# Binary convolution of a MetaFormer block: five passes over two planes of signs in place of six over one

### What is the reference?

```python
def conv_branch(x, gamma, beta_bn, W, b):            # called with layernorm over channels of x
    xn = batchnorm(x) * gamma + beta_bn
    m = mean(abs(xn), axis=channels)
    xb = sign(xn)
    alpha = sum(abs(W), (1, 2, 3)) / (Cin * 3 * 3)
    y = conv3x3(xb, sign(W), pad=1) + b
    return relu(y * box3x3(m) * alpha)

x = x + conv_branch(ln_c(x), ...)
t = tokens(x)                                         # one token of 64 values for each pixel
t = t + moe(ln_t(t), ...)                             # 8 experts, top 2, gelu
```

### What was edited?

`xs` gets a second plane for each image and pair. On an image's own half of the partitions plane 1 is a copy of plane 0; on the other half it holds the signs moved one row down and one column to the left against plane 0. A pass over plane 1 so takes two taps of image row 2 that lie side by side (6 and 7), and tap 8 is left for a fifth pass. Each of the four transfers writes both planes, reading its source twice. To make room in SBUF, five tiles that only the first pass uses (`stats`, `p1_pick`, `pct`, `cw_sign`, `pcs`) become parts of `cbc`.

```diff
-PASSES = 6
+PASSES = 5
+WIDE = W + 2
+PLANE = (H + 2) * WIDE
...
-        xs = sb("xs", [128, 2, 2, H + 2, W + 2], BF16)
+        xs = sb("xs", [128, 2, 2, 2, H + 2, W + 2], BF16)
...
+        early = cbc[:, :, :, :, :].rearrange("p b m i n -> p (b m i n)")
+        stats = early[:, 0:TOTAL * 6].rearrange("p (g s) -> p g s", s=6)
+        p1_pick = early[0:P1_ROWS, 1024:1280].bitcast(BF16).rearrange("p (q n) -> p q n", q=NQ)
...
-                    for half, row in ((rows, ROWS * k + 1), (other, ROWS * k)):
-                        sp.dma_start(xs[half, p.r, i, row:row + ROWS, :], sg[rows, b, :, :]).then_inc(shifted[b], 16)
+                    above = xs[other, p.r, i, 0, ROWS * k:ROWS * (k + 1), :].rearrange("p r c -> p (r c)")
+                    both = bass.AP(above.tensor, above.offset, [above.ap[0], [PLANE + WIDE - 1, 2], [1, ROWS * WIDE]])
+                    for dst in (both, xs[rows, p.r, i, :, ROWS * k + 1:ROWS * (k + 1) + 1, :].rearrange(
+                            "p a r c -> p a (r c)")):
+                        sp.dma_start(dst, sg[rows, b, :, :].rearrange("p r c -> p (r c)").unsqueeze(1).broadcast_to(
+                            [C, 2, ROWS * WIDE])).then_inc(shifted[b], 16)
...
                 for t in range(PASSES):
-                    dy, dx = 2 * (t // 3), t % 3
+                    plane, dy, dx = ((0, 0, 0), (0, 0, 1), (0, 0, 2), (1, 2, 0), (0, 2, 2))[t]
                     for i in range(2):
                         mm = pe.matmul(y_b[i * C:(i + 1) * C, :CH].rearrange("p (r c) -> p r c", c=W), cw_pass[:, i, t, :],
-                                       xs[:, p.r, i, ROWS * k + dy:ROWS * k + dy + ROWS, dx:dx + W],
+                                       xs[:, p.r, i, plane, ROWS * k + dy:ROWS * k + dy + ROWS, dx:dx + W],
                                        start=(t == 0), stop=(t == PASSES - 1))
...
-                    for dst, first in ((cw_pass[rows, d, 0:3, :], 0), (cw_pass[rows, d, 3:6, :], 6),
-                                       (cw_pass[rows, 1 - d, 0:3, :], 3)):
-                        nc.vector.tensor_copy(dst, taps[:, first:first + 3, :]).then_inc(taps_ready, 1)
+                    for dst, src in ((cw_pass[rows, d, 0:3, :], taps[:, 0:3, :]),
+                                     (cw_pass[rows, 1 - d, 0:3, :], taps[:, 3:6, :]),
+                                     (cw_pass[rows, d, 3, :], taps[:, 6, :]),
+                                     (cw_pass[rows, 1 - d, 3, :], taps[:, 7, :]),
+                                     (cw_pass[rows, d, 4, :], taps[:, 8, :])):
+                        nc.vector.tensor_copy(dst, src).then_inc(taps_ready, 1)
```

More of the change, by code:

```diff
@@ L202, in metaformer_block @@
         spread = sb("spread", [KP, QUAD + 2 * 128], BF16)
-        p1_pick = sb("p1_pick", [P1_ROWS, NQ, 128], BF16)
         rank = sb("rank", [TP, NT * 2, NE])
@@ L211, in metaformer_block @@
         b2s = sb("b2s", [KP, 2, 2, C], BF16)
-        cw_sign = sb("cw_sign", [C, TAPS, 2, C], BF16)
         cw_pass = sb("cw_pass", [128, 2, PASSES, C], BF16)
@@ L215, in metaformer_block @@
         GAMMA, BNBETA, CB, ALPHA, ALPHAB, MU, DEV, VARC, RS, TMP, SCL, SFT = range(12)
-        stats = sb("stats", [128, TOTAL, 6])
         mv = sb("mv", [128, 2])
@@ L233, in metaformer_block @@
         ob = sb("ob", [128, 2, CH])
+        early = cbc[:, :, :, :, :].rearrange("p b m i n -> p (b m i n)")
+        stats = early[:, 0:TOTAL * 6].rearrange("p (g s) -> p g s", s=6)
+        p1_pick = early[0:P1_ROWS, 1024:1280].bitcast(BF16).rearrange("p (q n) -> p q n", q=NQ)
+        pct = early[0:P1_ROWS, 1280:1728].bitcast(BF16).rearrange("p (a n) -> p a n", a=2)
+        cw_sign = early[0:C, 1792:2368].bitcast(BF16).rearrange("p (t d o) -> p t d o", t=TAPS, d=2)
+        pcs = early[0:TP, 2560:2560 + NT * P1_ROWS].bitcast(BF16).rearrange("p (a t r) -> p a t r", a=2, t=NT)
         p_stat = yr
@@ L247, in metaformer_block @@
         prl = sb("prl", [TP, 2 * NT * NQ])
-        pcs = sb("pcs", [TP, 2, NT, P1_ROWS], BF16)
-        pct = sb("pct", [P1_ROWS, 2, CH], BF16)
         mt = sb("mt", [TP, 2, NTP + 2, 2])
@@ L287, in metaformer_block @@
         misc_bf = misc_b[:, :].bitcast(BF16)
-        x2_b = xs[:, 0, :, :, :].rearrange("p i r c -> p (i r c)").bitcast(F32)[:, 0:PIX]
+        x2_b = xs[:, 0, :, :, :, :].rearrange("p i a r c -> p (i a r c)").bitcast(F32)[:, 0:PIX]
         stat_t = misc_b[0:TP, 0:NT * STAT].rearrange("p (t r) -> p t r", t=NT)
@@ L580, in p1_var_turn @@
                 if p.first() and a == 1:
-                    pe.wait_ge(taps_ready, 6)
+                    pe.wait_ge(taps_ready, 10)
                 to_pixels(bank[6 + a], p_stat[0:QUAD * len(P1_GROUP[a]), a, :]).then_inc(p_var_t, 1)
@@ L951, in _ @@
             nc.vector.memset(c15[:], 1.5)
-            nc.vector.memset(pcs[:], 0.0)
+            nc.vector.memset(pcs, 0.0)
             nc.vector.memset(cw_pass[:], 0.0)
@@ L1084, in _ @@
             nc.vector.bn_aggr(mv[:], stats[:].rearrange("p g s -> p (g s)")).then_inc(bn_dve, 1)
-            signs_of = xs[:, :, :, :, :].rearrange("p a i r c -> p (a i) r c")
+            signs_of = xs[:, :, :, :, :, :].rearrange("p b i a r c -> p (b i a) r c")
             for edge in (signs_of[:, :, 0:1, :], signs_of[:, :, H:H + 2, :], signs_of[:, :, 1:H, 0:W + 2:W + 1]):
```

### What did one profiled run look like?

How to read it: one execution, slowest core, us unless ns; L and a number is a source line. 1 busy time by engine, 2 the same in 40 slices (tenths; PEclk the granted TensorE clock), 3 DMA queues, 4 the chain that set the end, 5 groups by cost and what they waited for, 6 DMA issues and landing times.

```text
span 1642.5 us, 41461 instructions
## 1 busy us (share of the span) xinstructions
PE 1530.0 (93%) x9461; PEld 595.4 (36%) x9461; DVE 1388.4 (85%) x4535; ACT 1036.0 (63%) x1663; POOL 675.0 (41%) x2180
## 2 busy tenths in 40 slices
PE   5999957879999999999989998999999999999998
PEld 1333312324333333333333333333333333333332
DVE  2888880489999999899989997899899999999995
ACT  4666635657666667666766665666666666655554
POOL 1444420554444444444434443444444444444410
PEclk7999975979999999999999999999999999999999
DMA  5788845458888888878888887888878888776676
GB/s 138 244 261 257 257 170 139 135 154 247 253 248 245 234 246 244 238 232 247 242 219 240 243 247 207 232 246 248 224 235 243 248 244 242 215 209 201 194 210 181
DMA packets 165389, 367.86 MB, mean 224 GB/s; under 512 B 33552, under 2 KB 136320, under 8 KB 165152
## 3 DMA queue, kind: packets, MB, share of 16 engines
q1 hardware_dynamic: 164128, 364.63, 76.4%
q10 hardware_dynamic: 1024, 0.61, 0.1%
HBM read 283.92 MB, written 54.59 MB: 206 GB/s over the span
## 4 chain that ended last, share of the span: by engine, by line
PE 68%; issue 11%; DVE 8%; POOL 6%; DMA 3%; SPq 3%; ACT 1%; POOLq 1%; DVEq 0%; ACTq 0%
PE z L764 20%; PE bank L778 18%; PE bank L691 7%; PE bank L530 5%; PE bank L728 5%; PE bank L545 4%; PE bank L537 3%; DMA c_scratch<-stat 2%; PE bank L775 2%; DVE hs L1197 2%; PE z L530 1%; POOL rtz L1351 1%; POOL rtz L1352 1%; PE bank L747 1%; POOL rtz L1350 1%
## 5 line engine op out<-in xcount | busy, mean ns | idle before, releaser
L924 ACT ACTIVATE z<-z,b1s 128x896 f32<-128x896 f32 x448 | 422.0, 978 | 113.2 <-PE z L764 113.1
L1197 DVE TENSOR_TENSOR hs<-z,cbc 128x896 f32<-128x896 f32 x448 | 466.4, 1082 | 19.4 <-ACT z L924 7.4
L764 PE MATMUL z<-u,w1s 64*128 64x448 f32 x1792 | 406.0, 571 | 5.2 <-DVE hs L1197 5.1
L778 PE MATMUL bank<-hs,w2s 128*64 128x448 f32 x1792 | 405.8, 553 | 0.0
L764 PEld LDWEIGHTS z<-u,w1s 64*128 64x128 f32 x1792 | 155.0, 188 | 196.9 <-issue 119.7
L1389 POOL COPY cs<-cs 112x192 bf16<-112x192 bf16 x112 | 39.1, 349 | 391.2 <-DVE cs L1277 391.2
L904 ACT ACTIVATE stat<-bank 128x448 f32<-128x448 f32 x109 | 59.3, 544 | 192.1 <-PE bank L530 192.1
L778 PEld LDWEIGHTS bank<-hs,w2s 128*64 128x64 f32 x1792 | 110.7, 136 | 153.6 <-issue 128.3
L1350 POOL TENSOR_TENSOR rtz<-rt 112x8 f32<-112x8 f32 x336 | 67.4, 200 | 212.8 <-DVE rt L1178 195.2
L691 PE MATMUL bank<-xs,cw_pass 128*64 128x448 bf16 x1344 | 151.7, 361 | 0.0
L1397 POOL TENSOR_TENSOR x1t<-yr,xin 128x448 f32<-128x448 f32 x112 | 127.3, 1137 | 48.5 <-POOL rt L1353 35.4
(11 more groups left out here) (147 smaller groups left out, 2603.0 us busy)
## 6 DMA issues: line engine op xcount, KB each, us to landing
cbc<-c_scratch SPq DMA_DIRECT2D x224, 448.0 KB, 4.6
cbc<-c_scratch SPq DMA_DIRECT2D x448, 224.0 KB, 5.9
xin<-in_x_dram SPq DMA_DIRECT2D x168, 224.0 KB, 5.7
xs<-sg SPq DMA_DIRECT2D x448, 58.0 KB, 3.0
v_scratch<-x1t SPq DMA_DIRECT2D x112, 224.0 KB, 2.9
vt<-v_scratch SPq DMA_DIRECT2D x112, 224.0 KB, 6.0
out_dram<-ob SPq DMA_DIRECT2D x112, 224.0 KB, 5.0
xs<-in_x_dram SPq DMA_DIRECT2D x56, 224.0 KB, 3.5
```

Of the source, the lines that this page charges most:

```text
L764: pe.matmul(bank[2 * (m % 2) + i][:, :CH], w1s[rows, m * 128:(m + 1) * 128], u[rows, k, :], start=True, stop=True).then_inc(z_ps, 1)
L778: mm = pe.matmul(rows[i], w2s[:, m, :], hs[:, m, i, :], start=False, stop=(m == EP - 1))
L924: nc.scalar.activation(hidden, hidden, ACT.Gelu, bias=b1s[:, m:m + 1]).then_inc(h_done, 1)
L1197: nc.vector.tensor_tensor(hs[:, m, :, :], z[:, 2 * (m % 2):2 * (m % 2) + 2, 0:CH], cbc[:, b, m, :, :], ALU.mult).then_inc(s_done, 1)
```

### How fast was the old version?

| | |
|---|---|
| time, median of 3 runs | 1641.83 us (1641.09 to 1644.69) |
| profiled execution, its own time | 1644.34 us |
| profiled execution, span | 1642.5 us |
| TensorE busy (matmul) | 1530.0 us, 93% |
| VectorE busy | 1388.4 us, 85% |
| ScalarE busy | 1036.0 us, 63% |
| GpSimd busy | 675.0 us, 41% |
| packets of the main DMA queue, share of 16 engines | 364.63 MB, 76.4% |
| chain that ended last | TensorE 68%, issue 11%, VectorE 8%, GpSimd 6% |
| convolution (L691) | 1344 matmuls, 151.7 us busy |

### Did it help?

Run time stayed within half a per cent, up by 0.45%.

The changed kernel takes 1651.14 us (median of 16 runs, 1642.64 to 1657.05) beside 1643.73 us for the kernel before (16 runs, 1638.77 to 1647.98). The ratio is 1.0045, with a 95% interval of 1.0032 to 1.0058: it is slower by about 7 us.

The account below looks back on a forecast made before the run. TensorE was taken to bound the main stage at 11.17 us a chunk, meeting VectorE at 11.0 us after the change. Of at most 21 us saved over 112 chunks, about 14 us was counted: 1629 us, range 1614 to 1648.

Parts of the forecast that it names:

- that fits: Main stage, DMA queues: 232 KB more per chunk raises queue time from 9.5 to 10.3 us, within the 11.0 us available.
- the gain of the shorter convolution: Main stage: one pass less per chunk, two thirds to three quarters of at most 21 us arriving, about 14 us.
- One chunk takes 11.17 us ... For 112 chunks that is at most 21 us.: Main stage, TensorE busy throughout: removing a 0.19 us pass cuts each chunk from 11.17 to 10.98 us.
- VectorE's cycle of 10.96 us: Main stage: VectorE's cycle is as long as TensorE's shortened one, so both meet at 11.0 us and part of the gain is lost.
- The rival named for the other side: Main stage: delayed landing of routing weights makes store-to-broadcast the bound, about 11.7 us a chunk, 1670 us; slower overall 0.22.
- The sign: Whole kernel: chance 0.22 of being slower, beside 0.66 for faster and 0.12 for within 0.2%.

Follow-up runs that it names:

- the bytes alone: Changed kernel with transfers writing both planes, but the convolution back to six passes over plane 0; 1650.96 us, ratio 1.0041 to the kernel before.
- the passes alone: Changed kernel with five passes, but transfers writing plane 0 only and tap 7 left out; 1643.59 us, ratio 0.9998 to the kernel before.

### Why was the prediction wrong?

Forecast was 1629 us, 14 us faster; measured is about 7 us slower. **The main cause of the measured loss is the extra traffic at the turns of the loop**: with transfers that write both planes, but six passes as before, the kernel took 1650.96 us beside 1644.72 (+0.41%), as much as the whole change (+0.45%). With five passes and transfers that write one plane only (one tap left out) it took 1643.59 us (ratio 0.9998, 0.9977 to 1.0019), so no measurable gain stood against it. So two steps of the prediction failed: "that fits", by which the extra traffic cost nothing and which decided the sign, and the gain of the shorter convolution, 14 us expected and none measured.

1. **"One chunk takes 11.17 us ... For 112 chunks that is at most 21 us."** The 0.19 us for a pass was right. It was multiplied by the wrong number of chunks: the 11.17 us were read from one step of the loop, whose plain steps (those without a turn or a box filter) take 11.0 to 11.7 us, 11.4 in the mean. In the written-out steps outside the loop a step fell from 11.17 to 10.98 us, over 30 full steps by 5.0 us (158.6 + 180.8 against 156.4 + 178.0). In the loop, with 70 of the chunks, an iteration takes 161.9 us after and 161.7 before. In a step looked at closely, the time that the convolution saves comes back as a longer wait where TensorE transposes the routing weights, 0.53 us in place of 0.31.

2. **VectorE's cycle of 10.96 us.** This was read from one pair of starts and taken as its pace, equal to TensorE's new one; it is the shortest step of the loop's body. The mean of the plain steps there is 11.3 us after and 11.4 before. In the trace each step of the loop has some 25 register instructions of VectorE, about 1.0 us in sum, that the steps outside the loop have not. That stood in the trace before the change. With VectorE's gating of the convolution's result cut to half of each chunk and no other work changed, against five passes and single transfers, steps went from 11.3 to 11.2 us and the iteration from 161.6 to 160.4 us, which supports VectorE as the one that sets the pace; that the register instructions are what makes it slower in the loop is argued from their sum, not tested. How much more VectorE would have to lose until TensorE bounds the loop was not tried.

3. **"That fits" (10.3 us of DMA time out of 11.0).** The mean was right: the share of the DMA queues in the loop rose from 0.83 to 0.92, and the steps without a turn took no longer in sum (161.5 us an iteration with the bytes alone). But a mean share says nothing of the moment of a jump. When the engines jump back they need code, and its packets come late while the queues still carry what the kernel has issued, of which the last is just the four transfers of signs. TensorE's four stalls sum to 18.2 us in place of 14.2 in the two traces (15.9 with the bytes alone). With transfers of both planes (116 KB in place of 58) in only the last three steps of each iteration of the loop the ratio to the kernel before was 1.0032, with them everywhere but there 1.0018 (intervals 1.0013 to 1.0051 and 1.0001 to 1.0036), and without any 0.9998. These times alone leave the place open, but the traces of all eight kernels bear it out. Where transfers of 116 KB stand ahead of the turn (three traces), the first packet of code starts 2.0 to 3.0 us after the first engine's jump, in the mean of the four turns, and all engines stand still together for 10.0 to 12.7 us in sum; where they carry 58 KB there (five traces), it is 1.0 to 1.9 us and 5.1 to 7.7 us. One of the five had 116 KB in all other steps, and it too has 7.4 us. A jump out of the fetched stretch that forces a DMA fetch before execution goes on is what the Trainium skill, "Runtime: NRT & Kernel Launch", section "Instruction fetch mechanics", describes; the trace agrees, with packets of code of 8 and 16 KB at each jump and engines that stand still until such packets have landed.

4. **The rival named for the other side** was the loop from the store of the weights to the broadcasts, with 1670 us. It did not bind: the landing went from 6.5 to 6.7 us, and the loop's iteration without a turn from 161.7 to 161.9 us. The sign was on the list (chance 0.22), the mechanism was not.

5. **Not in the prediction at all: TensorE's clock.** In one step of seven TensorE waits for VectorE to take the box sums. TensorE comes there earlier with five passes and in every second of these steps waits 1.7 us where it waited 1.0 us. Behind such waits (1.57 to 1.69 us) the granted clock fell to 0.5 (1.2 of 2.4 GHz) in one to four of the ten box steps of the loop in each of four traces with five passes, and in none of 20 with six, whose waits are at most 1.24 us; such a step took 14.5 to 15.9 us instead of 13.0. Two passes done over again in just these steps made the kernel of five passes and single transfers faster, 1637.86 us (ratio 0.9967) against 1643.59 (0.9998). So at least a part of the 5 us saved outside the loop is given back here. That a drop of the clock follows the longer wait is shown by rows. That fewer drops made the 5.7 us is not shown by the one trace of each of these two runs, as both have one slow box step; the mean clock of all 12 executions of each supports it. It is 0.0047 below that of the kernel before with the passes alone, and 0.0018 below with the two passes done over again; in 1640 us that is at most 7.7 and 3.0 us of TensorE's work, by estimate. Half rate after idleness is what the Trainium skill, "TensorE: Matmul & The Clock Gate", Part 1, states; the rows agree on the rate, 3.36 us for eight matmuls against 1.77, but here it came behind a single wait of 1.7 us in a stretch otherwise full of matmuls.

What stays open: the bytes alone cost 0.41%, nearly 7 us, but TensorE's stalls at the turns of that single trace are only 1.7 us longer than before. Turns vary by 2 us between iterations of one execution. In the mean of all traces the standstill of all engines is 4.3 us longer with 116 KB ahead of the turns (three traces) than with 58 KB (five), and the four steps with a jump are 6.3 us longer (63.2 to 66.9 us against 54.5 to 63.1). TensorE often goes on at half clock after a long stall (first turn of the changed kernel: 0.50); how the 7 us divide between stall and clock was not separated.

### What carries over to other kernels?

Before an operation's saving is multiplied by its count, look separately at written-out steps and at loop steps: the same work may be bound by another engine in each, as here, where the loop adds register instructions. Transfers that fit the mean share of the DMA queues can still cost where the code jumps; keep the last steps of a loop's body light. Where the engine that gets faster already waits for another, its saving only lengthens the wait, and on TensorE a longer wait can also cost the clock.

### What did the runs show of the hardware?

- At a turn of the loop TensorE stands still for 2.3 to 5.5 us here, and all engines at once for 1.1 to 4.3 us. In the 32 turns of the eight traces the DMA share is 0.2 or less in the last half microsecond before the engines go on.
- The first packet of code after a jump starts later where more is queued: 1.0 to 1.9 us after the first engine's jump (mean of four turns, five traces) with transfers of 58 KB ahead of it, 2.0 to 3.0 us (three traces) with 116 KB.
- TensorE's granted clock fell to 0.5 after a single wait of 1.57 to 1.69 us in a stretch where it was otherwise busy without a gap, but only in some of such steps: of ten box steps in the loop, one with five passes and single transfers, four where in addition the transfers ahead of the turn carried 116 KB. The same wait, at the same place of another iteration, also passed at full clock.
- A transfer of 116 KB that reads its source twice lands 0.9 us later than one of 58 KB (3.9 against 3.0 us). Its size is not all of it: where 58 KB transfers stood in three steps among those of 116 KB, they landed after 3.7 us.
